# Mixer norms cut into four steps, weight pieces and splits moved to other units, placement in three parts and slot table in two

### What is the reference?

```python
x = x + attn(layernorm(x))            # x: 4 x 512 x 512, fp32
x = x + moe(layernorm(x))

def attn(x):
    h = rmsnorm(x)
    xp, z = split(h @ W_in.T)         # 1024 + 1024 columns
    x = x + (silu(causal_conv4(xp) + conv_b) * silu(z)) @ W_out.T
    return x + relu(rmsnorm(x) @ W_mlp1.T) @ W_mlp2.T        # 2048 hidden

def moe(x):                           # 16 experts, 6 of them for each token
    probs = softmax(x @ gate_w.T)
    idx = top_k(probs + gate_b, 6)
    y = sum over the chosen e of probs[e] * ((silu(x @ w1[e].T + b1[e]) * (x @ w3[e].T + b3[e])) @ w2[e].T + b2[e])
    return y + (silu(x @ ws1.T + bs1) * (x @ ws3.T + bs3)) @ ws2.T + bs2
```

### What does the change do?

A mixer norm was two steps (`stats` and `norm`, or `squares` and `scale`); it becomes four: statistics, root, scales and `nat`, the pass that writes the normalised rows, in four places of two units: behind a unit, ahead of the next, between that unit and the second half of the one before it (`mid`), and behind it. The transposes T stand one to three units later, and ahead of the D steps (`first`). The center pass stands two or three units later. Of 68 expert pieces 12 instead of 24 stand in the mixer, at listed units; the other 56 are spread over the first 31 MLP units. The splits of the layer's own weights stand at listed units. `places` is called in three parts at three units, and the slot table in two, at units 72 and 73 where it was at 70. Where `first`, `mid` and the other lists are put together, the order of the steps of a unit is fixed.

```diff
@@ -51,7 +51,7 @@
 EAT = 4 * WCOLS - EBUFS * 2 * ECOLS
 PARTS = 4
 PIECE = ECOLS // PARTS
-FIRST_PIECE, MIX_PIECES = 8, 24
+MIX_PIECES = (13, 15, 16, 17, 18, 20, 22, 23, 26, 27, 30, 31)
 N_STAGED = 16 + SHARED_UNITS[0]
 N_PIECES = E * PARTS + 2 * SHARED_UNITS[1]
 N_SPLITS = N_STAGED + N_PIECES
@@ -82,40 +82,49 @@
     at = {u[:4]: n for n, u in enumerate(units)}
     ahead = at[SHARED, 1, 0, 0]
 
-    before, after = ({n: [] for n in range(ahead + 2)} for _ in range(2))
-    after[0] += [("stats", 1), ("split", 2)]
-    after[1] += [("norm", 1), ("split", 3), ("consts", 1)]
-    after[2].append(("center", 0))
+    first, before, mid, after = ({n: [] for n in range(ahead + 2)} for _ in range(4))
+    after[0] += [("split", 2), ("stats", 1)]
+    before[1].append(("root", 2))
+    mid[1] += [("norm", 1), ("split", 3)]
+    mid[2].append(("nat", 0, 1))
+    after[5].append(("consts", 1))
     for b in range(2, NB):
-        after[at[MIX, 0, b, 0] - 5].append(("stats", b))
-        after[at[MIX, 0, b, 0] - 4].append(("norm", b))
-    for b in range(1, NB):
-        after[at[MIX, 0, b, 0] + 1].append(("center", b))
+        u = at[MIX, 0, b, 0] - 3
+        after[u - 1].append(("stats", b))
+        before[u].append(("root", 2))
+        mid[u].append(("norm", b))
+        after[u].append(("nat", 0, b))
+    for b in range(NB):
         u = at[MIX, 0, b, 0]
-        before[u - 2].append(("T", 0, b, 0))
-        before[u - 1].append(("T", 0, b, 1))
+        after[u + 4].append(("center", b))
+        if b:
+            first[u - 1].append(("T", 0, b, 0))
+            first[u].append(("T", 0, b, 1))
     for b in range(NB):
-        last = at[MIX, 1, b, 3]
-        after[last + 3].append(("squares", 1, b))
-        after[last + 3].append(("scale", 1, b))
-        before[last + 5].append(("T", 1, b, 0))
-        before[last + 6].append(("T", 1, b, 1))
+        u = at[MIX, 1, b, 3] + 5
+        after[u].append(("squares", 1, b))
+        before[u + 1].append(("root", 1))
+        mid[u + 1].append(("scale", 1, b))
+        after[u + 1].append(("nat", 1, b))
+        first[u + 3].append(("T", 1, b, 0))
+        first[u + 4].append(("T", 1, b, 1))
         after[at[MLP, 0, b, 1]].append(("X", b))
         last = at[MLP, 1, b, 3]
         before[last + 2].insert(0, ("final", b))
         for n, step in enumerate((("T", 2, b, 0), ("T", 2, b, 1), ("G", b), ("P", b))):
             before[last + 3 + n].append(step)
-        after[last + 6].append(("places", b))
-    after[at[MLP, 1, NB - 1, 3] + 7].append(("slots",))
-    for group in range(3):
-        for j in range(4):
-            after[16 * group + 3 * j + 3].append(("split", 4 * (group + 1) + j))
+        for part in range(3):
+            after[last + 6 + part].append(("places", b, part))
+    for part in range(2):
+        after[at[MLP, 1, NB - 1, 3] + 9 + part].append(("slots", part))
+    for w, u in enumerate((7, 11, 13, 15, 19, 21, 25, 29, 35, 38, 41, 44)):
+        after[u].append(("split", 4 + w))
     for j, u in enumerate((51, 54, 57, 60)):
         after[u].append(("split", 16 + j))
     inside = {}
     for p in range(N_PIECES):
-        late = p - MIX_PIECES
-        u = FIRST_PIECE + p if late < 0 else at[MLP, 0, 0, 0] + late * 31 // (N_PIECES - MIX_PIECES)
+        late = p - len(MIX_PIECES)
+        u = MIX_PIECES[p] if late < 0 else at[MLP, 0, 0, 0] + late * 31 // (N_PIECES - len(MIX_PIECES))
         if u in inside:
             after[u].append(("split", N_STAGED + p))
         else:
@@ -130,11 +139,11 @@
     for u in range(ahead - 2):
         due[u + (3 if u <= mixed else 2)] += down(u)
 
-    steps = [("stats", 0), ("norm", 0), ("split", 0), ("T", 0, 0, 0), ("T", 0, 0, 1), ("consts", 0), ("split", 1)]
+    steps = [("stats", 0), ("root", 2), ("norm", 0), ("split", 0), ("T", 0, 0, 0), ("T", 0, 0, 1), ("consts", 0), ("split", 1)]
     for n in range(ahead):
         if n == mixed:
             steps.append(("V", n - 1, None))
-        steps += due[n] + before[n] + [("U", n, inside.get(n) if n >= mixed else None)]
+        steps += first[n] + due[n] + before[n] + [("U", n, inside.get(n) if n >= mixed else None)] + mid[n]
         if 0 < n < mixed:
             steps.append(("V", n - 1, inside.get(n)))
         steps += after[n]
@@ -529,7 +538,7 @@
                     load_x(step[1] + 1)
                 elif kind == "final":
                     store_f(step[1])
-                elif kind == "slots":
+                elif kind == "slots" and step[1]:
                     load_table()
                 elif kind in ("U", "V"):
                     if step[2] is not None:
@@ -993,21 +1002,19 @@
                     kind = step[0]
                     if kind == "split":
                         split_high(step[1])
-                    elif kind == "stats":
-                        root(2)
-                    elif kind == "squares":
-                        root()
-                    elif kind == "norm" and step[1]:
-                        b = step[1]
-                        nat_free(0, b)
+                    elif kind == "root":
+                        root(step[1])
+                    elif kind == "nat":
+                        _, n, b = step
+                        nat_free(n, b)
                         scales_here()
-                        centered(acc[:, b], nat, norms[:, b, 2, :], norms[:, b, 3, :]).then_inc(nat_ready, 1)
-                    elif kind == "scale":
-                        b = step[2]
-                        scales_here()
-                        for t in range(NT):
-                            ins = act.activation(nat[:, t, :], acc[:, b, t, :], ACT.Copy, scale=small[:, 5, t:t + 1])
-                        ins.then_inc(nat_ready, 1)
+                        if n == 0:
+                            centered(acc[:, b], nat, norms[:, b, 2, :], norms[:, b, 3, :]).then_inc(nat_ready, 1)
+                        else:
+                            for t in range(NT):
+                                ins = act.activation(nat[:, t, :], acc[:, b, t, :], ACT.Copy,
+                                                     scale=small[:, 5, t:t + 1])
+                            ins.then_inc(nat_ready, 1)
                     elif kind == "center":
                         b = step[1]
                         act.wait_ge(nat_ready, b + 1)
@@ -1307,11 +1314,7 @@
                                   first_place[:].unsqueeze(1).to_broadcast([P, NT, E]), ALU.add).then_inc(freed, 1)
                 dve.wait_ge(freed, item + 1)
 
-            def places(b):
-
-                upto_here = running_sum(mask[:], (rank[:, 0], rank[:, 1]))
-                dve.wait_ge(cw_ready, b + 1)
-                link(dve.tensor_tensor(rank[:, 0], upto_here, mask[:], ALU.mult))
+            def places(b, part):
 
                 def picked(src, dst):
 
@@ -1321,16 +1324,22 @@
                         ins = dve.tensor_reduce(dst[:, b, :, k], pick[:, k % 2], AX.X, ALU.add)
                     link(ins)
 
-                picked(cw, weight_k)
-                link(dve.tensor_scalar(weight_k[:, b], weight_k[:, b], 1 / WS, None, ALU.mult))
-                picked(place, place_k)
-                link(dve.tensor_copy(place_i[:], place_k[:, b]))
-                dve.tensor_scalar(low_i[:], place_i[:], P - 1, None, ALU.bitwise_and)
-                link(dve.tensor_scalar(high_i[:], place_i[:], 7, None, ALU.logical_shift_right))
-                dve.scalar_tensor_tensor(out=table_i[:, b], in0=low_i[:], scalar=float(COLUMNS), in1=high_i[:],
-                                         op0=ALU.mult, op1=ALU.add).then_inc(places_ready, 1)
-
-            def slot_table():
+                if part == 0:
+                    upto_here = running_sum(mask[:], (rank[:, 0], rank[:, 1]))
+                    dve.wait_ge(cw_ready, b + 1)
+                    link(dve.tensor_tensor(rank[:, 0], upto_here, mask[:], ALU.mult))
+                elif part == 1:
+                    picked(cw, weight_k)
+                    link(dve.tensor_scalar(weight_k[:, b], weight_k[:, b], 1 / WS, None, ALU.mult))
+                else:
+                    picked(place, place_k)
+                    link(dve.tensor_copy(place_i[:], place_k[:, b]))
+                    dve.tensor_scalar(low_i[:], place_i[:], P - 1, None, ALU.bitwise_and)
+                    link(dve.tensor_scalar(high_i[:], place_i[:], 7, None, ALU.logical_shift_right))
+                    dve.scalar_tensor_tensor(out=table_i[:, b], in0=low_i[:], scalar=float(COLUMNS), in1=high_i[:],
+                                             op0=ALU.mult, op1=ALU.add).then_inc(places_ready, 1)
+
+            def slot_table(part):
 
                 def pair(n):
 
@@ -1340,14 +1349,15 @@
 
                     return slot_f[:, n:n + 1]
 
-                link(dve.tensor_scalar(slots_of[:], count[:], 0.0, None, ALU.is_gt))
-                used = running_sum(slots_of[:], (upto[:, 0], upto[:, 1]))
-                link(dve.tensor_copy(pair(3), used))
```

(18 more changed lines are left out.)

### What did one profiled run look like?

How to read it: one execution, slowest core, us unless ns; L and a number is a source line. 1 busy time by engine, 2 the same in 40 slices (tenths; PEclk the granted TensorE clock), 3 DMA queues, 4 the chain that set the end, 5 groups by cost and what they waited for, 6 DMA issues and landing times.

```text
span 1595.3 us, 26790 instructions
## 1 busy us (share of the span) xinstructions
PE 1516.4 (95%) x8356; PEld 825.5 (52%) x8357; DVE 816.4 (51%) x1534; ACT 595.9 (37%) x898; POOL 413.8 (26%) x446
## 2 busy tenths in 40 slices
PE   4999988999999999998999999899889999999998
PEld 2444434444444444443456666566556666666653
DVE  6677677755443566666244444344334444444435
ACT  4676566643222443331133333233223333333321
POOL 0000000000000006547024444344434444444410
PEclk8999999999999999998999999999999999999999
DMA  6115444458654554102255645786964664444444
GB/s 208 41 53 175 173 153 142 154 202 311 221 182 159 200 173 150 48 28 77 75 158 85 147 85 85 196 209 147 283 179 83 133 162 85 81 85 84 79 86 158
DMA packets 84389, 220.79 MB, mean 138 GB/s; under 512 B 11893, under 2 KB 12917, under 8 KB 83305
## 3 DMA queue, kind: packets, MB, share of 16 engines
q1 hardware_dynamic: 56232, 161.15, 29.5%
q0 software_dynamic: 28096, 58.84, 20.4%
HBM read 140.16 MB, written 79.79 MB: 138 GB/s over the span
## 4 chain that ended last, share of the span: by engine, by line
PE 78%; DMA 9%; DVE 7%; ACT 4%; issue 2%; POOLq 1%; POOL 0%; DVEq 0%; ACTq 0%
PE ring L668 24%; PE ring L777 20%; PE downs L679 16%; PE downs L796 11%; DMA sums_at<-rows,pair_now 8%; PE ring L766 2%; PE ring L786 2%; PE ring L711 1%; DVE stats L1141 1%; DVE tmp L1199 1%; ACT rows L906 1%; DVE acc L1520 1%; PE ring L688 0%; DVE weights L1133 0%; ACT weights L932 0%
## 5 line engine op out<-in xcount | busy, mean ns | idle before, releaser
L668 PE MATMUL ring<-xt,weights 128*128 128x512 f16 x2016 | 464.1, 388 | 18.7 <-DVE tmp L1199 15.8
L777 PE MATMUL ring<-weights,moe 128*128 x2664 | 416.3, 313 | 1.7 <-POOLq L621 1.1
L668 PEld LDWEIGHTS ring<-xt,weights 128*128 128x128 f16 x2016 | 199.9, 100 | 263.3 <-issue 20.4
L777 PEld LDWEIGHTS ring<-weights,moe 128*128 128x128 f16 x2664 | 260.1, 98 | 131.1 <-issue 3.8
L679 PE MATMUL downs<-weights,hidden 128*128 128x512 f16 x1392 | 313.8, 379 | 0.9 <-DVE acc L1520 0.9
L590 POOL DMA_INDIRECT place_at<-pair_i,table_i x96 | 97.6, 1016 | 614.9 <-DVE table_i L1330 586.8
L796 PE MATMUL downs<-weights,moe 128*128 x999 | 237.0, 383 | 16.7 <-DVE moe L1416 16.7
L679 PEld LDWEIGHTS downs<-weights,hidden 128*128 128x128 f16 x1392 | 136.0, 98 | 165.5 <-issue 1.7
L631 POOL DMA_INDIRECT sums_at<-rows,pair_now x111 | 177.5, 1599 | 146.9 <-ACT rows L979 110.8
L1416 DVE TENSOR_TENSOR moe<-ring,moe 128x384 f16<-128x384 f32 x111 | 61.9, 558 | 246.1 <-ACT moe L972 246.1
L796 PEld LDWEIGHTS downs<-weights,moe 128*128 128x128 f16 x999 | 98.4, 99 | 113.2 <-issue 21.9
(11 more groups left out here) (187 smaller groups left out, 1160.4 us busy)
## 6 DMA issues: line engine op xcount, KB each, us to landing
staged<-w_moe SPq DMA_DIRECT2D x64, 544.0 KB, 4.8
e_split<-moe SPq DMA_DIRECT2D x64, 544.0 KB, 3.4
weights<-e_split SPq DMA_DIRECT2D x16, 1408.0 KB, 7.5
weights<-e_split SPq DMA_DIRECT2D x16, 768.0 KB, 6.8
staged<-w_mlp SPq DMA_DIRECT2D x8, 1024.0 KB, 6.0
staged<-w_mix SPq DMA_DIRECT2D x8, 768.0 KB, 5.3
staged<-b_moe SPq DMA_DIRECT2D x16, 352.0 KB, 8.3
rows<-x SPq DMA_DIRECT2D x4, 1024.0 KB, 7.6
```

The source lines that it names most:

```text
L668: mm = pe.matmul(ring[:, 2 * slot + m, :], w_of(pw, w0, P), rows_t(px, k), start=(k == 0 and n == 0), stop=(k == KD - 1 and n == 2))
L777: mm = pe.matmul(ring[:, m, 0:HE], xs[:, i % 2, px, k * P:(k + 1) * P], expert(j, (2 * k + m) * HE, HE, pw), start=(k == 0 and n == 0), st ...
```

### What were the times without the change?

| | |
|---|---|
| median of 3 runs | 1593.85 us (1592.38 to 1593.87) |
| the profiled execution | 1596.95 us, span 1595.3 us |
| TensorE matmul (PE) busy | 1516.4 us, 95% |
| VectorE (DVE) busy | 816.4 us, 51% |
| ScalarE (ACT) busy | 595.9 us, 37% |
| GpSimd (POOL) busy | 413.8 us, 26% |
| chain that ended last | PE 78%, DMA 9%, DVE 7%, ACT 4% |
| load of an expert piece (544 KB), issue to landing | 4.8 us |

### What did the forecast say?

TensorE was taken to set the time in the mixer, idling where norms pile up on VectorE and ScalarE. Savings of 6, 16, 6, 8 and 2 us sum to 38 us, giving 1556 us, range 1540 to 1577.

### Faster or slower?

Change in run time: -0.63%.

The changed kernel takes 1584.96 us (median of 8, 1578.53 to 1585.76) against 1593.80 us (1589.29 to 1594.29) measured beside it: ratio 0.9937, 95% interval 0.9919 to 0.9954. That is 8.8 us of the 38 us forecast. The profiled execution took 1585.0 us (span 1583.3 us).

What follows compares the result with a forecast made beforehand.

Steps and rivals of the forecast that it cites:

- the mixer: Mixer stretch: norms spread over two units and later transposes cut TensorE's waits and clock loss; 28 us forecast.
- small waits at 600 to 700 us: Small TensorE waits at 600 to 700 us, claimed to give 2 us.
- Placement and table: Window 720 to 760 us: 10.2 us lost to idle time and clock, of which 8 us were to go.
- the rival that was called unlikely: MLP: 12 moved pieces double up, each showing its 4.8 us load; 58 us lost, 1614 us; held unlikely, slower 0.07.
- from 200 to 320 us: Mixer window: 12.0 us idle and 6.8 us clock cost, 16 of these 18.8 us claimed.
- The head: Mixer up to 120 us: 6 us from the 11.3 us wait and 6 us around 80 to 120 us, 12 us claimed.
- the transposes of the second batch: Mixer, 11.3 us wait for normalised rows: unit 2 would run ahead of these transposes, so about 6 us go.
- The other 6 us: Mixer, 80 to 120 us: 4.9 us lost and about as much before it; 6 us of both go.
- The later table: Start of the experts: a slot table three units later holds up the first expert; a smaller loss, no size or chance given.
- The clock: Around each wait the granted clock falls too; from 200 to 320 us this was put at 6.8 us.

### Why was the prediction right in its direction and wrong in its size?

**The main cause.** The prediction said 38 us less, 1556 us; it came to 8.8 us, 1585 us. Of the 29 us that are missing, 17 belong to the mixer, which was put at 28 us and whose parts gained 10.7 us when run alone, and 12.6 us are a loss that the sum put at nothing: the move of 12 expert weight pieces from the mixer into the MLP. (The 2 us of small waits at 600 to 700 us did not come either: the lead over the trace of before is 1.2 us at 603 us and 1.3 us at 702 us. Placement and table gave 2 us more than forecast.) With the pieces alone put back, the changed kernel took 1571.1 us, 21.4 us less than the kernel before. In the trace most of the 12.6 us lie at one place, near 380 us: TensorE waited 7.4 us there and ran on at a lower granted clock, 10.6 us together.

Three things meet there. First, the 4.35 MB store that clears the sums, the rows of x and an MLP weight block share the DMA engines with the pieces, and a piece load took 14.33 us instead of 4.8. That alone stops nothing: in the kernel before, a piece load behind the same store took 13.9 us, and TensorE had no wait from 340 to 590 us. Second, two pieces stand in one unit, so a second load, of 8.04 us, and a second split came behind the first. Third, the transposes of the last mixer batch now stand three units later, so that VectorE stood behind both splits with the copy that frees a PSUM slot. With the pieces put back the wait was 0.7 us, though a piece load took 13.8 us. With the store moved to where no pieces move, the wait was 1.4 us and the changed kernel took 1575.6 us, so 9.2 of the 12.6 us come from meeting the store. With the pieces moved in the kernel before, whose transposes come earlier, a load took 15.37 us, TensorE did not wait there, and the move cost 5.1 us. No run moved the transposes alone; their part is read from the traces. The changed kernel by windows of DMA (busy us of each engine, clock, DMA share, GB/s):

```profile
350.00:360.00 10.00, 10.00 (x48) 4.55 (x47) 8.02 (x15) 2.87 (x5) 0.00 (x0) 1.00 0.89 290
360.00:370.00 10.00, 10.00 (x48) 4.57 (x47) 6.08 (x8) 4.51 (x6) 0.00 (x0) 1.00 1.03 418
370.00:380.00 10.00, 10.00 (x52) 4.97 (x51) 2.52 (x2) 4.04 (x3) 0.00 (x0) 1.00 1.03 407
380.00:390.00 10.00, 2.56 (x12) 1.57 (x11) 5.85 (x5) 3.93 (x4) 0.00 (x0) 0.74 0.47 169
```

For 20 us the DMA engines were full at some 410 GB/s, and only after that did TensorE stop. The Trainium skill, page "DMA: Bandwidth & Descriptors", section "Issuing engines are not separate DMA queues", says that DMAs run on the same 16 engines and interleave, whichever engine started them; this trace agrees on the sharing, with 14.33 us for a load whose median is 4.8 us, though SyncE started both load and store here. The same page of the Trainium skill, section "Where 436 GB/s comes from", gives 435 GB/s as the fabric's ceiling and about 358 GB/s as the limit of the HBM side, which it says binds between HBM and SBUF; the 418 GB/s in the second row lie under the first and above the second, and there the measurement decides.

**One step that failed: the rival that was called unlikely, priced at nothing.** The prediction named the doubled pieces as the way to a slower kernel, and set them aside because VectorE and ScalarE have room in the MLP. They have (8.02 of 10 us busy on VectorE at most, above), but a step that waits for a load holds an engine without being busy. ScalarE's wait for expert pieces from 340 to 590 us was 17.3 us before, 48.1 us after and 16.5 us with the pieces put back. First the kernel before, then the kernel after, then the pieces back (total us, times, longest us):

```profile
ACT moe L932 <- DMA staged<-w_moe: 17.3, 6, 5.9
```

```profile
ACT moe L941 <- DMA staged<-w_moe: 48.1, 14, 5.3
```

```profile
ACT moe L941 <- DMA staged<-w_moe: 16.5, 6, 5.8
```

As the rival put it, 4.8 us for each of 12 pieces, it was too large: 58 us against 12.6 measured. Most waits for a load fell into time that nobody needed: with the store moved, ScalarE still waited 47.9 us for pieces, and the kernel was 18.0 us faster than before. It was one meeting that counted.

**The other step that failed, and the larger: the mixer, 28 us forecast.** The norms in four steps with the splits in their new places, run alone, gained 10.7 us. The mechanism was right, the size was not. In the trace of the kernel after the lead at the end of the mixer (unit 34) is 16.3 us, and in that of the norms alone it is 17.0 us there but 12.7 us at unit 75, so even without moved pieces a part of the gain is lost again behind the mixer. By windows 16 us were claimed from 200 to 320 us and the traces show 11.1 (18.8 us lost before, 0.9 us of it counted both as idle time and as clock, and 7.7 after). The head was mis-sized: 12 us were claimed up to 120 us, and at unit 23, the last before 225 us, the lead is 4.5 us. One unit does run ahead of the transposes of the second batch, and unit 3 behind them starts 4.6 us earlier, of the 6 us forecast; but the rows come 1.3 us later than before, and the wait for them is still 9.4 us, where 11.3 were counted as 5. The other 6 us, for the time around the window from 80 to 120 us, did not come. That window loses 4.3 us where it lost 4.9: the old waits for the convolution turned into new ones. In the kernel after, a split of a weight, now right ahead of the second transposes of a batch, holds up the copy of the transposed rows, and TensorE waits for it twice by 2.4 us; the second time, in the chain that ended last:

```profile
127.84 1.48 ACT weights L941
129.34 1.76 DVE weights L1140
131.10 1.15 DVE xt L1493
132.29 5.66 PE ring L677 x18
```

Later a split stands in the same unit as the pass that writes the normalised rows, with the sums of a batch behind both:

```profile
242.74 2.54 ACT rows L1015 x4
245.28 1.81 ACT weights L941
247.12 1.17 DVE weights L1140
...
249.32 2.49 DVE acc L1530 x4
```

That these two places and the wait of 9.4 us are what is left in the mixer is read from the trace; no run moved the splits alone. That fewer pieces in the mixer would relieve it, which the prediction did not claim but the change seems to rest on, is not so: with the pieces alone moved the kernel before got 5.1 us slower and its waits in the mixer stayed (10.2 us for the convolution from 130 to 340 us in both).

**What was right.** Placement in three parts and the slot table in two were put at 8 us; alone they gained 9.8 us, and the window from 720 to 760 us, which lost 10.2 us, loses 0.3 us. The later table did not hold up the first expert, whose products start 17.0 us behind unit 75 in both traces. The clock was rightly counted as a part of each wait: from 200 to 320 us the granted clock was 0.96, 0.92 and 0.95 before and 1.00 in all three windows after, with idle time still in two of them.

### What carries over to other kernels?

Work moved to a stretch where the engines look idle must also fit its transfers: count the loads and stores of a unit against the rate of that stretch, and look for large transfers that happen to lie there. In a schedule in which all engines walk one list, a step that waits for a load holds back everything behind it, so a background load should not stand ahead of the copy that frees a PSUM slot. When a change has several parts, price each by itself: here two parts gained 10 us each and a third gave 13 back. And price it where it will stand: the same move of pieces cost 5 us in the kernel before and 13 us beside the later transposes.

### What was not expected of the hardware?

A store of 4.35 MB that nothing waits for tripled the time of a 544 KB load issued 5 us behind it, 14.33 us against 4.8, and itself took 14.8 us to land. Loads issued behind it in three other traces took 13.8 to 15.4 us, among them the kernel before, so this was no accident of one execution. After the 7.4 us of waiting, the granted clock was 0.74 in the window from 380 to 390 us (full is 2.4 GHz, the lower level 1.2 GHz), and the next 24 products took 7.26 us instead of 5.18: with the slow transposes, 1.97 - 0.87 + 7.26 - 5.18 = 3.2 us on top of the wait. Waits of 3.9 us in a 40 us window, as from 240 to 280 us after, left the clock at 1.00, where 4.5 us in the same window before came with 0.92. Before, the waits of 1.7 and 2.8 us lay 1 us apart, with eight transposes between them; after, those of 2.5 and 1.3 us had twelve products of 2.7 us between them. What decides between the two stays open. So does why the changed kernel's runs fall into two groups, three near 1579 and five near 1585 us; the trace shown here is of the upper one, and the wait of 7.4 us is shown for that group alone.
